# A five-engine interleaving order of a two-layer transformer and Mamba kernel, laid anew for all eight batches

## The diff under test

Only the five strings of `ORDER` change. Each engine has the same number of steps of each letter as before (TensorE still 203 `w`), so every instruction stays; the position among the other streams differs. The core of the diff: ScalarE's first lines and VectorE's whole string.

```diff
--- before.py
+++ after.py
@@ -38,43 +38,43 @@
...
     "act": """
-        ppppppppppppppxpcxpxpccccpccccccccccccccccccccccpnpppppfpfpfcmmmmpmmccccscccsccsccsscsccccsscccs
-        sccssccccsssscnpppppclfppflfpmmpmmmmcccssccccsccccscsccsccsscccsccssscsscccsscnppppplfcppflpfmmm
-        mpmmccsccscccsccccsscsccccsscccsssscccsscccsscpnppppflfcpplpfmmmmpmmccccsscccccssccscsccccsssccc
...
+        ppppppppppppxpppcxpxppccccccccccccccccccccccccccnpppffppppfcmpmmmpmmscccscccccscccscccssccccscss
+        ccssscccsccsssncpppppfflpplpfmmpmmmmssccccccscccssscccccsscccsccsccsscccscssccspnppppplffplpfmmp
+        mmmmsscccccscccsccssccccscccssscccsscccccssccssnpppppflflppfpmmmpmmmssscccccsscscccsscccccssccss
...
     "dve": """
-        ppxxpxxxxxxpccccccccccccccccccccccccccNnccnncffcfffpccccpfffffccfccfmcccccccmcccccccmmssssssssss
-        sssssssssssNsnsssccnoocncfocfcfffpccllpfffffxcclccfcfcmcccccmcccccccmmssssssssssssssssssssNssnss
-        slnocnoccfccfcofffpccpllfffffcclfccfcmcccccclmcccccccmmssssssssssssssssssssssNnnsssnfoffffoccocc
-        ccplplfffffcclfccfccmcccccccmcccccccmmssssssssssssssssssssNssnlsssnocconfoccffffplpcclccffffflcc
-        fccfmcccccccmcccccccmmsssssssssssssssssssssNsnsssnnoccolofccccfpfffccpllfffffcclfccfcmccccccmccc
-        cccclmmssssssssssssssssssssssNsssnonccnfofccofffccllccfffffcclccfccfmcccccccmcccccmmssssssssssss
-        sssssssssNsnsssnonfffffolofllffffffmlmmmssssssssssssssssssssssssslooollll
+        ppxxpxxxpccccccccccccccccccccccccccxxNxnnccnfffffccccpfffffccpccfccfcmcccccccmcccccmcmssssssssss
+        sssssssNsssnssnssnsfffoffoccocccccplcplfffffcclccfcfcmcclccccmcccccmmcssssssssssssssssssssNssnss
+        snonfffofxcofcccclcplpfffffcclccfccfcmclcccccmccccccmmcsssssssssssssssssNsssnssnssnsfffoffoocccl
+        clfffffpcplcfccfcmcccccccmcccmccmccccscsssssssssssssssssssNssnssslnocconfoffffcclcccclpffffflpcc
+        fccfcmccccccmccccmccmcsssssssssssssssssNsssnssnssnsfffoffocclcoccflcclpffffpcclfccfcmlcccccccmcc
+        ccccmmcssssssssssssssNssssssssnsssnonfoccfofffccllccfffffcclccfccfmcccccccmccccmccmcssssssssssss
+        sssssssNsnsssnsnsfffoffoolfllffffffmllmmmsssssssssssssssssssssssssooollll
...
```

More of the change, by code:

```diff
@@ L40 @@
     "sp": """
-        ppppppccpccpcppppcccrrprcpcrrpprrrrpplcccrrcrpprrcpprrrrppllcrcpcrprcrrppcrrrrppllcccrrpcrprrpcp
-        rrrrppllcrccrprpccrrpprrrrppllcrpcrrcrrpcppcrrrrppllcccrrrrrccrrrrllrrrrrrrrrlll
+        pppppppcccppccpppcccrrprcrcrrrrppprppplpcclcrrrrrccrrrrppplpccrrrrpccrcrrlrrpppplpcpppccrrrrrrcc
+        rrrpppllcccpprrrrrccrrrpprppllcccrrrcrcpprrprprrppllcccrrrrcrcrrrrllrrrlrrrrrrll
     """,
     "pool": """
-        xppcppppppccnpppffpuuuuuuuuuuuuuuucumcnoppllffcppuuuuuuuuuuuuuuuumncopplplffpuuuuucuuuuuuuuuucum
@@ L46 @@
-        nopplffppuuuuuuuuuuuuuuumulcncoppllpffpmuuuuuuuuuuuuuuuuccnoppllffmppuuuuuuuuuuuucuuuunoclffuuuu
-        umuuuuuuuuuuuclnolffuuuuuuuuuuuuuuuumloll
+        xppppcppppccnppffpmpcuuuuuuuuuuuuuuuucnoplpplffpmcuuuuuuuuuuuuuuuucnolppplffpuuuuuuuuuuuuucmuucu
+        nolppffppmuuuuuuuuuuuuuuuucclnolppffpplmuuuuuuuuuuuuuuuccunolpplffpcpmuuuuuuuuuuuuuuuunolcffcuuu
+        uuuuuuuuuuuumunollfflmuuuuuuuuuuuuuuuuoll
     """,
     "act": """
-        ppppppppppppppxpcxpxpccccpccccccccccccccccccccccpnpppppfpfpfcmmmmpmmccccscccsccsccsscsccccsscccs
@@ L51 @@
-        sccssccccsssscnpppppclfppflfpmmpmmmmcccssccccsccccscsccsccsscccsccssscsscccsscnppppplfcppflpfmmm
-        mpmmccsccscccsccccsscsccccsscccsssscccsscccsscpnppppflfcpplpfmmmmpmmccccsscccccssccscsccccsssccc
-        ssscccssccccsspnppppplpfflpfmcpmmmmmccccscccsccssccscsccccsscccsssccscsscccsscnppppplcppfflfpmmm
-        mpmmccccscccssccccscsccssccssscccssccscscccsscnlfcflfmmmmmmccccsscccsccscccsccsccsscccsssscccssc
-        ccsscnffllfmmmmmmssssssssssssssssll
+        ppppppppppppxpppcxpxppccccccccccccccccccccccccccnpppffppppfcmpmmmpmmscccscccccscccscccssccccscss
@@ L56 @@
+        ccssscccsccsssncpppppfflpplpfmmpmmmmssccccccscccssscccccsscccsccsccsscccscssccspnppppplffplpfmmp
+        mmmmsscccccscccsccssccccscccssscccsscccccssccssnpppppflflppfpmmmpmmmssscccccsscscccsscccccssccss
+        ccccccsscccssccnppppplfflppfpmmmpmmmssccccccscccsscccsccccssccsccscsccscccsssspncpppffplpplfpmmm
+        mpmmssccccccccssccccssscccssccsccsccccssscccssnlffclfmmmmmmsscccccscsccscccscccccsscccsssscccscc
+        csscnsffllfmmmmmmssssssssssssssssll
     """,
     "dve": """
-        ppxxpxxxxxxpccccccccccccccccccccccccccNnccnncffcfffpccccpfffffccfccfmcccccccmcccccccmmssssssssss
@@ L65 @@
+        fccfcmccccccmccccmccmcsssssssssssssssssNsssnssnssnsfffoffocclcoccflcclpffffpcclfccfcmlcccccccmcc
+        ccccmmcssssssssssssssNssssssssnsssnonfoccfofffccllccfffffcclccfccfmcccccccmccccmccmcssssssssssss
+        sssssssNsnsssnsnsfffoffoolfllffffffmllmmmsssssssssssssssssssssssssooollll
     """,
     "pe": """
-        pppppppxppppppxxccwwccccwccccccwcccccccpccccccccccccccccccccccccccccwccccccwcNccccnpccnnpcpwwpcp
-        pccwwffccffwwwwwwwwwwwpwfccfwccwcccmmmccmccmccmmccwccccccccccccccccccsccwwccccsccsccccsNccccswww
@@ L69 @@
[L69 to L77, removed]
+        ppppwwpppwppwwpxpppxccccccccccccxccccccwwcwpccccccccccccccccccccccccccccccccccccccNwcwwnncpnpccc
+        wwwwpffccpffwwwwccppfwccfwwccpwccmccmccmmccmccmmcccwwccccccccccccccccccscwccwcccccscccsscNccscww
@@ new lines @@
+        wwnsnpnsppsspopccffcpccwclclccflfwclpwwlwwwlfccfcwccwwwwwwmccmmcmccmccmmccwccwwcccccwccccccwwscc
+        cccccccscccNccccssccccsscnpswnpnsspoccppplfccfclcclfflwwwwwwpclwwlwfwccfwwccccwmccmcmmccmccmmccc
+        ccwwcccccccccwccccwwccscccccsccscccscNccccccspnsnnpswpwwsspopfccwflpwclcflflcwwwwwwcllffccwwwcwp
+        wcwmccmmccmccmccmcwwmccwwwwccccccccccccsccccccsccccsccwccccsccccNccccscspnsnsnspccopppccplwflccf
+        cclfflccwwwwlwwwwlwfwfccwwwwpccwwwmccmcmmccmccmwccmwccccccccccccccccccsccccsccccccscccNcccscnsps
@@ L78 @@
+        npnpswscspcowfpfcccffcllwwcwlpcwlwwwwlwcwflfccwwwcpwwwcmccmmccmccmccmwccmccccccccccccwwccccccccc
+        ssccwcscccNcccccscsccsnsnnssocclcwwcflflccfflwwwwwllccfwccfcwcwcwwwwmccmmccmccmccmwccmwccwwwwccc
+        ccwccccccccsccccccccccccsccsscNcccccsnnnssssowfffflllllwwflfwwwwwwwwwwwmmmmwmmwmwwwwwwwwsswsswws
+        swwwsssowwlwwwlllllwwwwwwwwwww
     """,
```

## What the kernel has to compute

```python
x = _layernorm(x + _L0_attn_ref(x, ...))   # 16 heads of 8: softmax attention and a "line" attention, gated
x = _layernorm(x + _L0_ffn_ref(x, ...))    # gated FFN 128 -> 352 -> 128, inputs quantised to fp4 in blocks of 16
x = _layernorm(x + _L1_attn_ref(x, ...))   # Mamba: conv, dbc, softplus, scan over 256 steps, 256 channels x 16 states
x = _layernorm(x + _L1_ffn_ref(x, ...))    # FFN 128 -> 512 -> 128 whose weights get a rank-one-sum update from x

# the scan of the Mamba block
def step(hc, inp):
    a, b = inp
    hc = a * hc + b
    return (hc, hc)
hs = scan(step, 0, (exp(delta * A), delta * B * x1))
y = einsum('tbdn,btn->btd', hs, C)
```

## Where the time went without the edit

| | before |
|---|---|
| median of 3 executions | 819.67 us |
| lowest and highest | 811.2 and 821.59 us |
| profiled execution's own time | not kept apart from the three above |
| span of the profiled execution | 812.3 us, 12171 instructions |
| TensorE busy (matmuls) | 690.8 us, 85%, of which 109.7 us are `zero_bf` matmuls into `ps_y` |
| VectorE busy | 619.0 us, 76% |
| ScalarE busy | 410.1 us, 50% |
| GpSimd busy | 391.0 us, 48% |
| mean granted TensorE clock | 0.943 |

### Its profile

The page is one execution under the profiler, slowest core; times in us unless marked ns, Lnnn a source line. Parts: engine busy times, 40 slices in busy tenths (PEclk is TensorE's granted clock), DMA queues, the critical chain, the costliest instruction groups (busy, mean ns, idle before and its releaser), DMA issues. The chain is left out here.

```text
span 812.3 us, 12171 instructions
## 1 busy us (share of the span) xinstructions
PE 690.8 (85%) x4422; PEld 409.4 (50%) x4422; DVE 619.0 (76%) x1083; ACT 410.1 (50%) x832; POOL 391.0 (48%) x475
## 2 busy tenths in 40 slices
PE   6468878997999889989899989989889888978477
PEld 2234536555655555545654565555644565445124
DVE  1385295897779986888879976998699787984592
ACT  1223532962468363854378254844387237833542
POOL 6522140793239543773339623864367203910591
PEclk7568998998899999899999989999999999999799
DMA  5221400640026300650045201640055003200320
GB/s 137 66 115 37 137 1 9 196 170 8 1 55 216 117 1 6 201 172 11 2 123 193 72 1 30 203 143 8 2 181 183 18 9 122 91 8 1 135 74 14
DMA packets 41241, 66.40 MB, mean 82 GB/s; under 512 B 8041, under 2 KB 30398, under 8 KB 38846
## 3 DMA queue, kind: packets, MB, share of 16 engines
q1 hardware_dynamic: 39006, 64.58, 24.9%
q10 hardware_dynamic: 2176, 1.05, 0.5%
HBM read 57.68 MB, written 7.86 MB: 81 GB/s over the span
## 5 line engine op out<-in xcount | busy, mean ns | idle before, releaser
L586 POOL TENSOR_TENSOR shared<-u,bcrow 128x512 f32<-128x512 f32 x128 | 204.8, 1630 | 74.2 <-DVE u L952 36.9
L963 DVE TENSOR_TENSOR_SCAN shared<-ps_f,shared 128x512 f32<-128x512 f32 x128 | 151.1, 1209 | 8.5 <-ACT ps_f L733 4.4
L865 DVE TENSOR_REDUCE mx<-ps_s 128x2 f32<-128x512 f32 (+1 forms) x192 | 124.9, 685 | 38.6 <-PE ps_s L1005 36.8
L1005 PE MATMUL ps_s<-stack_mem 72*128 72x128 bf16 (+3 forms) x1024 | 140.6, 253 | 12.4 <-DVE mx L865 6.2
L1005 PE MATMUL ps_y<-shared,ident 128*128 128x512 f32 (+1 forms) x288 | 124.8, 564 | 19.4 <-DVE shared L972 17.7
L733 ACT ACTIVATE ps_f<-delta,amat 128x255 f32<-128x255 f32 x256 | 111.3, 477 | 34.1 <-DVE shared L963 33.6
L1005 PEld LDWEIGHTS ps_s<-stack_mem 74*128 74x128 bf16 (+1 forms) x1024 | 81.2, 100 | 69.2 <-DVE mx L865 15.9
L670 ACT ACTIVATE probs<-ps_s 128x512 f32<-128x512 f32 x192 | 104.2, 598 | 18.2 <-PE ps_s L1005 18.1
L1005 PE MATMUL ps_y<-zero_bf 128*128 128x512 bf16 x419 | 109.7, 388 | 2.0 <-DVE zero_bf L806 1.1
L551 POOL TENSOR_TENSOR rstd<-mv,cst 128x2 f32<-128x2 f32 x32 | 8.4, 262 | 170.5 <-DVE mv L786 170.5
L1005 PEld LDWEIGHTS ps_y<-shared,ident 128*128 128x128 f32 x288 | 50.5, 191 | 62.1 <-issue 30.2
(11 more groups left out here) (213 smaller groups left out, 1044.0 us busy)
## 6 DMA issues: line engine op xcount, KB each, us to landing
bcrow<-bc_dram SPq DMA_DIRECT2D x64, 512.0 KB, 4.2
stack_mem<-stack_dram SPq DMA_DIRECT2D x96, 192.0 KB
stack_dram<-parts SPq DMA_DIRECT2D x24, 256.0 KB, 5.9
x_tm<-in_L_attn_x_dram ACTq DMA_DIRECT2D x8, 128.0 KB, 3.4
xb<-in_L_attn_x_dram SPq DMA_DIRECT2D x8, 128.0 KB, 2.1
out_dram<-y_out SPq DMA_DIRECT2D x8, 128.0 KB, 2.2
fmem<-in_L_attn_conv_w_dram SPq DMA_DIRECT2D x1, 512.0 KB
lmem<-in_L_ffn_W_dram SPq DMA_DIRECT2D x2, 256.0 KB
```

What stands on the lines that cost most here:

```text
L586: G.tensor_tensor(bx[:, j % 2, c], u[:, c].unsqueeze(1).to_broadcast([P, 2, T]), bcrow[:, j % RING, 0], ALU.mult).then_inc(bx_sb, 1)
L865: V.tensor_reduce(mx[:, a, min(i, 1), hd[0]:hd[-1] + 1:2], ps_s[:, n % 2].rearrange("p (h n) -> p h n", h=len(hd)), AX.X, ALU.max).then_in ...
L963: V.tensor_tensor_scan(hs[:, j % HB, c].rearrange("p n t -> p (n t)"), ps_f[:, c, :], bx[:, j % 2, c].rearrange("p n t -> p (n t)"), 0.0, ...
L1005: return nc.tensor.matmul(o, lhsT, rhs, start=start, stop=stop, **kw)
```

## Measured

Run time went down by 2.8%.

The kernel after takes 794.03 us (median; 790.86 to 800.62) against 819.23 us before, a ratio of 0.972 with a 95% interval of 0.9655 to 0.9785. It is 25 us faster. Each ratio here is taken against executions of the kernel before that ran beside it, and leaves out those that lie more than 1.5% above the fastest of their kernel; the medians are over all. Beside the later runs the kernel before took 815.8 to 817.8 us in the median, so the change is worth 22 to 25 us. The execution with the profile took 796.39 us and its span is 794.7 us, 17.6 us under the span of before, which fell on a short execution.

What follows compares the result with a forecast made beforehand. It took the in-order chain of FFN, Mamba projections and scan through the same PSUM banks as the bound. Savings of 13 and 7 us made 20, less a quarter 15, hence 805 us, between 786 and 823 in 8 of 10 cases.

Steps and rivals of the forecast that it cites:

- 13 us for the normalisation: End of the first, third, fifth and seventh scan: spreading the attention's normalisation between ready scan steps saves 3.25 us each, 13 us.
- the in-order chain FFN, Mamba projections, scan through the same PSUM banks: Whole round: this chain of a batch, with VectorE's waits inside it, sets the pace; no engine is full.
- In the others little changes: End of the scans other than the first, third, fifth and seventh: little changes, with no saving counted.
- the quantisation follows the last scan step at once: VectorE behind four scans: the next FFN's quantisation comes directly after the last scan step; no price of its own.
- The entry to the scan, 7 us: Start of seven scans: ScalarE no longer exponentiates attention tiles first, saving about 1 us each, 7 us.
- What comes back, 5 us: Row maxima on VectorE: later attention tiles and maxima can lengthen waits for TensorE, already 36.8 us; a quarter of the gain.
- The stall in mid-scan: Seven scans: late normalisation transposes stall VectorE 2.44 us or more at three waits each, about 828 us; slower by over 2% 0.13.

## Afterwards

### Why the prediction was right, and where it was not

The prediction was 805 us, faster, with 786 to 823 us as range; the kernel takes 794.0 us. The direction held. The size was 25 us instead of the 15 of its sum, as the largest term was not in the sum. That the sum came this near is in part luck: its largest term, 13 us for the normalisation, was worked out from waits that only one of the four scans had at that size, and the range held the 819 us of before as well.

**The main cause.** The next FFN's first steps now follow the scan on VectorE, TensorE and ScalarE together, and most is won at two places, behind the first and the fifth scan. From the last scan product to the FFN's gate product the traces show 25.5 us and 21.6 us before, 15.2 and 9.6 us after. With only these two stretches laid as before on the three engines, and all else of the change kept, the kernel took 818.7 us, 0.998 (0.9933 to 1.0032) of the time of before: the gain was gone. Not all of it is the normalisation: with that alone put back the two stretches took 18.3 and 12.7 us, still some 7 and 9 us less than before. Nor is it the clock: behind the fifth scan the granted clock is 1.00 in both kernels and 21.6 us became 9.6, as the quantisation no longer stands among row maxima and tail steps of another batch. The edit of the two stretches overshoots, though: its two rounds, from one scan's start to the next, lost 11.9 and 11.1 us, while between the two kernels the same rounds differ by 8.9 and 4.3 us. TensorE lost its clock in both stretches (0.67 and 0.70 granted), and the fifth has 8 zero-operand matmuls where the kernel before has 18. So the run shows that the new order does not win without these two places, not that they make up all 25 us; the third round became 8.6 us shorter too, and no run takes that apart.

**What bounds the kernel.** The prediction named the in-order chain FFN, Mamba projections, scan through the same PSUM banks. That fits what was measured: no engine's instructions changed, and the gain went when a piece of this chain was laid as before. The Trainium skill's page "PSUM — Partial Sum Buffer" (Engine vs sequencer instructions) says that the queues of ScalarE, VectorE and GpSimd are strictly first in, first out and that matmuls start in program order. The traces agree: with the two stretches laid as before, a score tile whose bank had been free for 4.0 us started only behind a transpose that waited 3.57 us for its input.

**The normalisation inside the scan, 13 us.** The size came out near: with it alone put back to the scan's end the kernel took 803.6 us, 9.6 us more. The step behind it failed. The prediction took the 3.25 us that VectorE waited for TensorE in the third scan (0.81 and 2.44 us) four times; in the trace before, the first batch had no such wait, the fifth 0.22 and the seventh 0.29 us, together 3.8 us and not 13. Nor did the scans become shorter: they became 21 us longer in sum, as they took in the normalisation's work among others, and the stretches behind them shorter. What the trace with the normalisation put back shows in place of these waits is 1.16 us of waiting for GpSimd's `rstd`, a step of the layer norm, behind each of the four scans, which the new order fills with a scan step.

**"In the others little changes", and the quantisation.** This step missed. The prediction said that the quantisation follows the last scan step at once in four scans, and gave that no price of its own; it is the largest term, with the gain gone when only two of these stretches were laid as before (818.7 us). Behind the second scan, too, 4.2 us were won, while the stretch behind the sixth became 3.1 us longer. The trace before offered for it 8.7 us from the scan's end to the first quantisation step behind the fifth scan, 3.2 us of them the end of the normalisation and the rest maxima and tail steps.

**The entry to the scan, 7 us.** Not settled. With the entries as before the kernel took 800.4 us, 6.4 us more in the median, but the intervals overlap (0.9716 to 0.9827 against 0.9655 to 0.9785), and the trace shows work moved from behind `delta`, the scan's first input, to ahead of it: 16.0 us more there, 9.6 us less in the scans. The wait that the term was read from did not shrink: the prediction took the scan's 0.96 us for ScalarE in the third scan for each of seven; all such waits add up to 4.4 us in the trace before and 6.5 us after.

**What comes back, 5 us.** The prediction feared longer waits of the row maxima for TensorE; they grew from 36.8 to 38.9 us. The stall in mid-scan that it named as the way to a slower time did not come: the waits for TensorE at the end of the third scan fell from 0.81 and 2.44 us to 0.17 us. Its price was not added up right, either: three waits of 2.44 us in seven batches are 51 us, which gives 856 us and not 828. The stall was real in another order: with the normalisation, the FFN's first steps and the entries laid anew in the kernel before, the normalisation waited 2.24 and 2.37 us for TensorE in the first scan, the scan grew from 34.9 to 46.7 us, and the kernel took 860.9 us.

**The parts do not stand alone.** The prediction added independent terms. With the quantisation put back on VectorE alone the kernel took 842.3 us, 48 us more than the change's kernel. In the kernel before, the FFN's first steps put ahead made it 834.3 us, and with the normalisation and the entries as well 860.9 us, where adding the parts up had said 792 to 798. In these runs each engine's order was only good with the orders of the others.

**TensorE's clock.** The prediction left it out. Before, TensorE waited 3.26 us behind the first scan and the granted clock then fell to 0.50 (1.2 GHz); after, the wait is gone there and the clock stayed at 1.00. In return it fell behind the sixth scan in the trace after, where the stretch grew from 19.5 to 22.6 us. On the whole no clock was won: the mean granted clock is 0.943 in the trace before and 0.931 after, so the 25 us do not come from a faster TensorE. How much of a single stretch is clock stays open: with 16 pairs of zero matmuls put into the idle places of the two stretches laid as before, the kernel took 815.9 us against 818.7, within their intervals.

### What to carry to other kernels

When every engine runs in order, look for the step that hands on the resource that sets the round (here, as far as these runs show, the PSUM banks between scan and FFN), and put the whole path from there to its next use, on all engines that it crosses, ahead of work that only has to be done some time. Move such a path as a whole: a step moved on one engine alone leaves the others waiting in the wrong place, and can cost twice what the right order gains. Price the time between the resource's release and its next use from the timeline; that gap, not the waits named in the list, was the largest term here. Before a wait read in one round is multiplied by the number of rounds, read the others: here only one of four had it.

### What the runs showed of the hardware

The same wait of TensorE can cost its clock or not. Behind the sixth scan the kernel after and the kernel with the entries put back run the same steps, and TensorE waited 3.29 us in the one and 3.30 us in the other for the same transpose. In the first the granted clock fell to 0.50 and the stretch to the gate product took 22.6 us; in the second it held and the stretch took 16.1 us. First the kernel after, then the other:

```profile
613.39 0.69 PE L1009 MATMUL ps_n<-ident,x 128*128 128x128 f32 x2 [3.29 <-DVE x L794]
619.64 2.71 PE L1005 MATMUL ps_f<-wguT,xqT_mem 128*128 128x352 f32 x4
```

```profile
616.08 0.44 PE L1009 MATMUL ps_n<-ident,x 128*128 128x128 f32 x2 [3.30 <-DVE x L794]
619.87 1.45 PE L1005 MATMUL ps_f<-wguT,xqT_mem 128*128 128x352 f32 x4
```

So a lost clock cost 6.5 us in one stretch. A shorter wait went with the loss as well: with the stretch behind the fifth scan laid as before, TensorE waited 1.95 us and soon after 0.88 us for VectorE, and from 547.4 us on the granted clock was 0.50. The Trainium skill's page "TensorE: Matmul & The Clock Gate" (What's actually happening) says that the clock has two states, 1.2 and 2.4 GHz, set by how busy TensorE has been. The traces agree: the four gate matmuls took 1.45 or 2.71 us and nothing in between in these rows.
